# Attention exponentials moved among the last row maxima, and delta-rule decays reordered, in a two-layer kernel on eight cores

## The edit

In layer 0 the first half of the row maxima is turned and copied in turn 11 (before: 12), and GpSimd's split of it stands behind its eighth expert product (before: behind its twelfth). The 12 exponentials of the first four heads are placed in turns 16 to 19 of the loop and behind it, each with its causal masking (`keep`) a little later, and the score banks are assigned anew. The tables of layer 1 are asked for on the sync engine's queue, once the first half of the maxima has come back, ahead of the second half's write. In layer 1 the last query projections (`qkv`, 6) go ahead of the first expert tile, `gam` is cut into four, the later two broadcast reads of `Gam` wait for the earlier two, the last two `prepk` go ahead of part of `taps` and of `rows` and `gpick`, and the value projections all use bank 4, so that `sub` no longer waits for ScalarE's reading of bank 5.

```diff
--- before.py
+++ after.py
@@ -38,7 +38,7 @@
 KROWS = KINDS * HD
 NU = 40
 MBANK = [(0, 4, 6, 2)[u % 4] for u in range(NU)]
-SBANK = [((1, 3, 0, 2, 4)[n % 5] if n < 36 else (3, 0, 2, 1)[n % 4]) for n in range(48)]
+SBANK = [(1, 3)[n % 2] if n < 8 else (0, 4, 1, 3, 2)[(n - 8) % 5] if n < 36 else (3, 0, 2, 1)[n % 4] for n in range(48)]
 SPOS = (0, 6, 2, 8, 4, 10)
 MROWS = KROWS + 3
 EPS0, EPS1 = 1e-5, 1e-6
@@ -137,13 +137,16 @@
         if v >= 5:
             order.append(("wbd", down))
             down += 1
-        order += {13: [("setup",)], 9: [("maxneg", 0)], 12: [("maxT", 0), ("maxrows", 0)]}.get(v, [])
-    order += [("wbd", down), ("wbd", down + 1), ("maxneg", 1)]
+        order += {8: [("maxrows", 0)], 9: [("maxneg", 0)], 11: [("maxT", 0), ("maxact", 0)]}.get(v, [])
+        if v >= 16:
+            order += [("exp", 0, 2 * (v - 16)), ("exp", 0, 2 * (v - 16) + 1)] + ([("keep", 0, 2 * (v - 17) + 1)] if v > 16 else [])
+    order += [("wbd", down), ("exp", 0, 8), ("exp", 0, 9), ("wbd", down + 1), ("maxneg", 1), ("keep", 0, 7), ("keep", 0, 9), ("maxT", 1)]
+    order += [("exp", 0, 10), ("exp", 0, 11), ("keep", 0, 11), ("maxact", 1), ("maxrows", 1), ("pv", 0, 0)]
     down += 2
-    for g in range(NQ):
+    for g in range(1, NQ):
 
         last = g == NQ - 1
-        fill = {0: [("pv", g - 1, 1)] if g else [], 1: [("pv", g - 1, 3), ("pv", g - 1, 2)] if g else [("maxT", 1), ("maxrows", 1)],
+        fill = {0: [("pv", g - 1, 1)], 1: [("pv", g - 1, 3), ("pv", g - 1, 2)],
                 3: [("nd",)] if last else [], 4: [("pv", g, 0)], 5: [("rep",), ("pv", g, 1)] if last else []}
         for j in range(6):
             order += [("exp", g, 2 * j), ("exp", g, 2 * j + 1)] + fill.get(j, [])
@@ -164,7 +167,7 @@
 PARTS = ((0, 4, 0), (4, 8, 6), (8, 12, 0), (12, 16, 2), (16, 20, 6), (20, 24, 3), (24, 28, 5), (28, 32, 6))
 HBANK = tuple(7 if f % 2 else 3 for f in range(FIRST_PART)) + (2,) * (EF * FC - FIRST_PART)
 KBANK = (7, 0, 6, 1)
-QBANK = (2, 3, 4, 5, 2, 3, 2, 5, 4, 5) + (4,) * (HV - 2)
+QBANK = (2, 3, 4, 5, 2, 3, 2, 5) + (4,) * HV
 ZBANK = (0, 7, 7, 0, 4, 5, 6, 7)
 KQBANK = (1, 0, 6, 7)
 
@@ -195,15 +198,15 @@
     order += [("gba",), ("qkv", 0), ("gab",), ("qkv", 2), ("taps", 0, (1, 2, 3)), ("gg",), ("gr",), ("cz", 0), ("silu", 0), ("sz", 0), ("qkv", 4)]
     order += [("gc",), ("taps", 2, (1,)), ("gcT",), ("low", 0), ("low", 1), ("low", 2), ("taps", 2, (2, 3)), ("ssq", 0), ("silu", 2), ("cz", 1), ("sz", 1)]
     order += [("taps", 4, (1, 2, 3)), ("ssq", 2), ("ssr", 0), ("gfe",), ("keys", 0), ("sst", 0), ("stat", 0), ("keys", 1), ("rise", 0), ("rise", 1)]
-    order += [("gam", 0), ("rise", 2), ("low", 3), ("rise", 3), ("rr", 0), ("xt0",), ("keys", 2), ("keys", 3), ("fh", 0)]
-    order += [("prepk", 0), ("prepk", 1), ("rows",), ("gpick",), ("gelu", 0), ("qkv", 6), ("fh", 1), ("gelu", 1), ("fo", 0), ("taps", 6, (1, 2, 3))]
-    order += [("fh", 2), ("fo", 1), ("fh", 3), ("gam", 1), ("gelu", 2), ("gelu", 3), ("prepk", 2), ("prepk", 3)]
-    made[:] = [4, 3]
+    order += [("gam", 0), ("gam", 1), ("rise", 2), ("low", 3), ("rise", 3), ("rr", 0), ("xt0",), ("keys", 2), ("keys", 3), ("qkv", 6), ("fh", 0)]
+    order += [("prepk", 0), ("prepk", 1), ("gam", 2), ("fh", 1), ("qv_mm", 8), ("prepk", 2), ("taps", 6, (1,)), ("gelu", 0), ("gelu", 1)]
+    order += [("fo", 0), ("fh", 2), ("fo", 1), ("fh", 3), ("gam", 3), ("prepk", 3), ("taps", 6, (2, 3)), ("gelu", 2), ("gelu", 3), ("rows",), ("gpick",)]
+    made[:] = [4, 2]
+    order += ffn_rest()
     def v_and_tiles(m):
 
         tiles = ffn(2)
-        ahead = {8: [("qv", 8), ("qv_mm", 9), ("fo", 2)], 9: [("qv_act", 9)]}.get(m, [("qv", m)])
-        return ahead + tiles[:2] + [("qvb", m), ("vtap", m)] + tiles[2:]
+        return [("qv_act" if m == 8 else "qv", m)] + tiles[:2] + [("qvb", m), ("vtap", m)] + tiles[2:]
 
     order += v_and_tiles(8) + [("statk",), ("facc", 0), ("wfT",)] + v_and_tiles(9) + [("sub", 0)]
     order += v_and_tiles(10) + v_and_tiles(11) + [("sub", 1), ("wfTc",), ("facc", 1)] + v_and_tiles(12)
@@ -476,6 +479,9 @@
                                   ).then_inc(*s[("d_m", "d_m2")[half]].up16)
 
             max_rows(0)
+            sp_.wait_ge(*s["d_m"].at(32))
+            for n in LATE:
+                sp_.dma_start(load[n], weights[n]).then_inc(*s["w_late"].up16)
             max_rows(1)
 
             def first_experts():
@@ -497,6 +503,8 @@
                 sp_.dma_start(scrg, gT).then_inc(*s["d_gs"].up16)
                 sp_.wait_ge(*s["d_gs"].at(16))
                 for c in range(NT):
+                    if c >= 2:
+                        sp_.wait_ge(*s[f"d_gr{c - 2}"].at(16))
                     part = bass.AP(tensor=scrg.tensor, offset=c * HV * P, ap=[[0, P], [1, HV * P]])
                     sp_.dma_start(Gam[:, 2 * c:2 * c + 2, :].rearrange("p a b -> p (a b)"), part).then_inc(*s[f"d_gr{c}"].up16)
 
@@ -647,8 +655,9 @@
                 if n % 24 == 0:
                     need("d_m2" if n else "d_m", 32)
                 pair = 2 * g + i // 6
-                free = (("a_sg", NPAIR), ("v_t", NPAIR), ("v_max", NU - 3), ("v_max", NU), ("v_max", NU - 2))
-                bk = [after(*(free[m] if m < 5 else ("a_p", earlier(SBANK, m) + 1)), SBANK[m]) for m in (n, n + 1)]
+                free = {1: ("a_sg", NPAIR), 3: ("v_t", NPAIR), 0: ("v_max", NU - 3), 2: ("v_max", NU), 4: ("v_max", NU - 2)}
+                past = [earlier(SBANK, m) + 1 for m in (n, n + 1)]
+                bk = [after(*(("a_p", k) if k else free[SBANK[m]]), SBANK[m]) for m, k in zip((n, n + 1), past)]
                 parts = {0: [(0, 0)], 2: [(1, 0), (3, 384)], 4: [(2, 0)]}[i % 6]
                 for kt, col in parts:
                     for hh in range(2):
@@ -774,7 +783,7 @@
 
                 def qv(m):
 
-                    need(*{8: ("v_cv", 3), 9: ("v_cv", 8), 10: ("a_vw", 1)}.get(m, ("a_vw", m - 8)))
+                    need(*{8: ("v_cv", 3)}.get(m, ("a_vw", m - 8)))
                     mm(bank[QBANK[m]][:, :], W["Wqkvz"][:, m * P:(m + 1) * P], zT, start=True, stop=True
                        ).then_inc(*s["p_qv"].up)
 
@@ -1081,11 +1090,6 @@
                 fn(V32[:, :, :, 0:HD], bank[6][:, :].rearrange("p (t h d) -> p t h d", t=NT, h=NH), ACT.Copy
                    ).then_inc(*s["a_v"].up)
 
-            def setup():
-
-                for n in LATE:
-                    act.dma_start(load[n], weights[n]).then_inc(*s["w_late"].up16)
-
             def late_setup():
                 act.wait_ge(*s["w_late"].at(16 * len(LATE)))
                 fn(neg_a[:, :], W["alog"][:], ACT.Exp).then_inc(*s["setup_a"].up)
@@ -1114,7 +1118,7 @@
                 act.wait_ge(*s["p_mT"].at(half + 1))
                 fn(nmt[32 * half:32 * half + 32], bank[5][0:32, 0:P], ACT.Copy).then_inc(*s["a_nmt"].up)
 
-            steps = {"maxrows": maxrows, "flat": flat, "latT": latT_, "fv": fv, "setup": setup, "late_setup": late_setup, "gu": gu, "exp": expo}
+            steps = {"maxact": maxrows, "flat": flat, "latT": latT_, "fv": fv, "late_setup": late_setup, "gu": gu, "exp": expo}
             for step in L0:
                 steps.get(step[0], nothing)(*step[1:])
 
@@ -1188,11 +1192,11 @@
                     act.wait_ge(*s["g_tap"].at(3 * (m - 2 * HK + 1)))
                     fn(vT[:, m - 2 * HK, :], vT[:, m - 2 * HK, :], ACT.Silu).then_inc(*s["a_vT"].up)
 
-                def gam(pair):
-                    if pair == 0:
+                def gam(c):
+                    if c == 0:
                         act.wait_ge(*s["v_gT"].at(2))
                         fn(eG.rearrange("p a b c -> p (a b c)"), bank[6][:, 128:224], ACT.Exp).then_inc(*s["a_eG"].up)
-                    for i in range(NT * pair, NT * pair + NT):
+                    for i in range(2 * c, 2 * c + 2):
                         act.wait_ge(*s["g_rise"].at(i + 1))
                         fn(Gam[:, i, :], Gam[:, i, :], ACT.Exp).then_inc(*s["a_gam"].up)
 
@@ -1675,7 +1679,7 @@
                 link(last, alone=True)
 
             steps = {"fstat": fstat, "fnorm": fnorm, "fT": fT, "flat": flat, "fq": fq, "fk": fk, "fks": fks, "froute": froute, "fw": fw,
-                     "hdt": hdt, "max": smax, "maxneg": maxneg, "exp": keep, "pv": pv, "nd": nd, "rep": rep, "nd_last": nd_last,
+                     "hdt": hdt, "max": smax, "maxneg": maxneg, "keep": keep, "exp": lambda g, j: keep(g, j) if g else None, "pv": pv, "nd": nd, "rep": rep, "nd_last": nd_last,
                      "late_setup": late_setup, "attn_out": attn_out}
             for step in L0:
                 steps.get(step[0], nothing)(*step[1:])
@@ -1839,7 +1843,6 @@
 
                     if i == 0:
                         dve.wait_ge(*s["v_nt"].at(NT))
-                        dve.wait_ge(*s["a_vw"].at(2))
                         link(v.memset(twin[:, :], 0.0))
                         link(v.memset(twin[:, 0:BS * BS:BS + 1], 1.0))
                         dve.wait_ge(*s["d_blk"].at(32))
```

## The computation

```python
# x: (8, 512, 128)
xn = layernorm(x)
x = x + L0_attn(xn) + L0_ffn(xn)
xn = layernorm(x)
x = x + L1_attn(xn) + L1_ffn(xn)

def L0_attn(x):            # 16 heads of 8, latent keys and values, rope, causal
    q, k, v = rope(x @ W_q), rope(norm(x @ W_dkv) @ W_uk), norm(x @ W_dkv) @ W_uv
    return softmax(causal(q @ k.T / sqrt(8))) @ v @ W_o

def L0_ffn(x):             # 32 experts, 4 of them per token, and a shared one
    ...

def L1_attn(x):            # gated delta rule: 4 key heads, 8 value heads of 128
    q, k, v, z = split(rms(x) @ W_qkvz)
    q, k, v = silu(causal_conv4(q, k, v))
    for t in tokens:       # S: 128 x 128 for each value head
        S = S * exp(g[t])
        S = S + outer(k[t], (v[t] - k[t] @ S) * beta[t])
        o[t] = q[t] @ S
    h = x + (rms(o) * silu(z)) @ W_out
    return h + moe(rms(h))  # 8 experts, 2 per token

def L1_ffn(x):             # 8 experts with gelu, all computed, weighted by the top 2
    ...
```

## The kernel as it stood

| what | value |
|---|---|
| profiled execution | 325.11 us; span of its slowest core 323.3 us |
| busy over the span | PE 90%, VectorE 69%, ScalarE 47%, GpSimd 34% |
| chain that ended last | PE 52%, VectorE 19%, DMA 10%, issue 7%, GpSimd 5%, ScalarE 3% |
| 48 exponentials (L1111) | 21.1 us, 538 ns each |
| tables of layer 1 on ScalarE's queue, 56 to 112 us | 3.33 MB |
| substitution (L1849, L1851) | begins at 167.6 us, last step ends at 192.6 us |
| 160 to 193 us | PE busy 32.8 of 33.0 us, ScalarE 28.0, VectorE 25.4 |

### Its profile

One profiled execution on the slowest core, in us unless ns is written; L12 is line 12 of the kernel. 1 busy time (PEld: TensorE's weight loads), 2 busy tenths in 40 slices (PEclk: granted clock), 3 DMA queues, 4 the chain that ended last, 5 costly groups with the idle time before them and its releaser, 6 DMA issues.

```text
span 323.3 us, 5350 instructions; the slowest of 8 cores (318.6 to 323.3 us)
## 1 busy us (share of the span) xinstructions
PE 290.7 (90%) x1903; PEld 185.4 (57%) x1903; DVE 222.9 (69%) x728; ACT 150.6 (47%) x280; POOL 110.3 (34%) x101
## 2 busy tenths in 40 slices
PE   6999999985888899965999984999999999999995
PEld 2443436664123554532676652668898998777763
DVE  5589898792468548759749993628998675455853
ACT  1242220110897029769388894532452535435430
POOL 3430045592200020699377884023404040401000
PEclk9999999998599999999799999599999999999999
DMA  7987378594030000623331225000000000102001
GB/s 158 316 316 198 84 172 197 156 268 149 15 124 2 0 3 1 152 108 68 42 95 60 67 65 121 12 0 2 2 0 2 4 2 0 65 2 65 2 1 32
DMA packets 19623, 25.27 MB, mean 78 GB/s; under 512 B 10004, under 2 KB 14060, under 8 KB 19340
## 3 DMA queue, kind: packets, MB, share of 16 engines
q1 hardware_dynamic: 17020, 14.18, 17.4%
q10 hardware_dynamic: 2576, 10.75, 10.7%
HBM read 21.91 MB, written 3.01 MB: 77 GB/s over the span
## 4 chain that ended last, share of the span: by engine, by line
PE 52%; DVE 19%; DMA 10%; issue 7%; POOL 5%; ACT 3%; SPq 1%; POOLq 0%; DVEq 0%; ACTq 0%
PE bank L614 4%; PE bank L540 3%; DVE bank L1851 3%; DVE arena L1849 3%; ACT arena L1111 3%; PE bank L670 3%; DMA scrm<-arena 2%; DMA arena<-scrk 2%; PE bank L601 2%; PE bank L948 2%; DVE arena L1819 2%; PE bank L606 2%; PE bank L938 2%; PE bank L909 2%; PE bank L979 2%
## 5 line engine op out<-in xcount | busy, mean ns | idle before, releaser
L991 PEld LDWEIGHTS bank<-wring,arena 128*128 128x128 f32 x256 | 34.1, 195 | 16.7 <-issue 12.3
L991 PE MATMUL bank<-wring,arena 128*128 128x128 f32 x256 | 34.5, 280 | 1.6 <-DVE arena L1819 1.4
L979 PE MATMUL bank<-arena,wring 128*128 128x512 f32 x64 | 33.5, 604 | 1.7 <-DVE arena L1819 1.3
L1339 POOL TENSOR_TENSOR arena<-arena 128x512 f32<-128x512 f32 x16 | 20.3, 1274 | 33.2 <-DMA arena<-scrw 24.8
L1273 ACT ACTIVATE arena<-bank,w_small 128x512 f32<-128x512 f32 x32 | 22.0, 690 | 20.6 <-PE bank L979 20.3
L1381 POOL TENSOR_TENSOR arena<-arena 128x511 f32<-128x511 f32 (+2 forms) x24 | 27.5, 1146 | 11.6 <-ACT arena L1184 10.3
L1610 DVE CUSTOM_DVE_ANT_0 junk<-bank,arena 128x384 f32<-128x384 f32 (+2 forms) x64 | 27.4, 486 | 5.4 <-PE bank L632 5.4
L1111 ACT ACTIVATE arena<-bank 128x512 f32<-128x512 f32 (+1 forms) x48 | 21.1, 538 | 16.5 <-PE bank L656 16.4
L1097 ACT ACTIVATE arena<-bank 128x512 f32<-128x512 f32 x17 | 10.2, 598 | 33.1 <-PE bank L601 28.4
L1184 ACT ACTIVATE arena<-bank,w_small 128x512 f32<-128x512 f32 x32 | 20.3, 691 | 4.7 <-PE bank L778 2.6
L1626 DVE TENSOR_TENSOR arena<-arena 128x256 f32<-128x256 f32 (+1 forms) x24 | 12.1, 514 | 15.0 <-ACT arena L1111 14.7
(11 more groups left out here) (309 smaller groups left out, 597.0 us busy)
## 6 DMA issues: line engine op xcount, KB each, us to landing
arena<-scrw SPq DMA_DIRECT2D x32, 128.0 KB, 3.9
wring<-in_w_last ACTq DMA_DIRECT2D x6, 512.0 KB, 3.3
arena<-scrg SPq DMA_DIRECT2D x4, 512.0 KB, 8.3
w_Wqkvz<-in_Wqkvz ACTq DMA_DIRECT2D x1, 1536.0 KB
arena<-in_gu ACTq DMA_DIRECT2D x1, 1152.0 KB, 11.1
wring<-in_w_last SPq DMA_DIRECT2D x2, 512.0 KB, 3.8
arena<-in_attn ACTq DMA_DIRECT2D x1, 848.0 KB, 13.1
arena<-scrq SPq DMA_DIRECT2D x4, 192.0 KB, 5.2
```

Of the source, the lines that this page charges most:

```text
L979: mm(bank[HBANK[f]][:, :], wring[:, e % 2, k * P:(k + 1) * P], xn1T, start=True, stop=True).then_inc(*s["p_fh"].up)
L991: last = mm(bank[o][:, t * P:(t + 1) * P], GH[:, f % 2, t * P:(t + 1) * P], wring[:, e % 2, FC * P + k * D:FC * P + (k + 1) * D], start=(f ...
```

## On the chip

The edit saved 4.0% of the run time.

The kernel is faster: ratio 0.9602 to the kernel before, 95% interval 0.9476 to 0.9728. That is 13 us of 328.1, the mean of the two runs of before that the comparison keeps (327.79 and 328.35 us); the changed kernel's took 313.04, 315.86 and 316.15. (In some executions of either kernel the cores of one die show a lower granted clock and the time is longer, so the medians of the first four executions of each, 332.56 us after and 333.94 before, are nearly alike; the ratios here leave the long executions out.) The profiled execution took 315.86 us, its slowest core 314.1.

A forecast was written before the change was run, and what follows sets the result against it. The prediction took chains of waits in layer 0 (first maxima through DRAM, ScalarE's exponentials) and layer 1 (VectorE ahead of the substitution) as the bound; 6.5 plus 3 gave 9.5 us, from 327.8 to 318 us, range 309 to 331.

The forecast's parts named there:

- 6.5 from layer 0: Layer 0, first maxima's split, DRAM trip and exponentials: 3.6 + 5.1 - 2 gives some 6.5 us gained.
- 3 from layer 1: Layer 1, earlier substitution: only 3 us counted, as PE is busy 32.8 of 33 us from 160 to 193.
- the substitution start some 5 us sooner: Layer 1, VectorE: routing weights (4.4 us) and part of the taps go behind the last decay product.
- 3.6 of idle PE: Layer 0, 72.0 to 80.2 us: PE busy 4.56 of 8.2 us, the end hanging on a small transfer.
- 5.1 of exponentials moved: Layer 0: twelve exponentials leave the stretch ScalarE bounds, where 27 instructions took 11.55 us; 5.1 us gained.
- 2 for their scores: Layer 0: score matmuls of the twelve exponentials, now inside PE's full stretch, cost about 2 us.
- the way to the other side: Layer 0: late maxima and second half's write behind tables; some 10 us, no layer 1 gain, 335 us; slower 0.06.
- The chances: Whole kernel: faster by over 2% 0.77, within 2% 0.17, slower 0.06.

## Afterwards

### Why the prediction came out right in sum and wrong in its parts

The prediction gave 318 us, 3% less, with a range of 309 to 331; the kernel took 313 to 316 us, and the gain is 4.0% (2.7 to 5.2) where 3% was forecast. That the sum came so close is luck in part. It was 9.5 us, 6.5 from layer 0 and 3 from layer 1. The traces have the parts the other way round: in the mean of the cores 4.0 us from layer 0 and 7.7 from layer 1 (5.6 - 0.4 + 2.5). The two halves run alone point the same way: layer 1's edits alone gave ratio 0.969 to the kernel before, layer 0's alone 0.986, though the two intervals (0.952 to 0.987 and 0.973 to 0.999) overlap.

**The main cause: the diagonal substitution of layer 1, a serial chain on VectorE, starts 5.7 us sooner, because the last decay product and the bank that VectorE clears for it are both ready sooner.** Counted from the end of layer 0 it starts after 49.3 us instead of 55.0 and takes the same 26.0, so that its end comes 5.6 us sooner, of 11.6 us in all in the mean of the cores. Putting the routing weights and the query taps back ahead of the last two decay products alone cost 3.1 us of that, on the wait for the diagonal blocks; putting the second value projection back into bank 5 alone cost 3.9 us, on the wait for ScalarE. With all of layer 1's edits taken out and layer 0's kept, the cost was 3.7 us: each of the two undone alone loses about what both are worth. Either one undone took the kernel from ratio 0.960 (0.948 to 0.973) to 0.983 (0.966 to 1.000) and 0.988 (0.977 to 0.999).

In layer 1 the forecast had the substitution start some 5 us sooner, and that size was right (5.7), though it named only the earlier decay products and not the bank. The step that failed is the next one, which counts only 3 us because TensorE (PE) is full: "from 160 to 193 us PE is busy for 32.8 of 33 us, so I count 3 us of it". A PE that is full over a stretch says that the stretch will not get shorter; it does not say that it cannot begin sooner, and PE had 6.1 us idle between 137 and 153 us ahead of it, waiting for the same query taps and decays. With layer 1's edits alone the substitution ended 75.2 us behind layer 0, within 0.2 us on all cores, 5.7 us earlier than before in the mean, and the way from there to the first inverse grew by only 0.4 us, so the expert tiles took back almost nothing. The forecast also had no term for what follows: TensorE, its tiles done, waits for the solved blocks to come back from DRAM, and in the kernel before its clock then fell to half on every core. Before, core 7:

```profile
200.00:204.00 4.00, 1.34 (x31) 1.30 (x32) 2.29 (x7) 0.85 (x2) 0.00 (x0) 0.69 0.55 87
204.00:208.00 4.00, 4.00 (x49) 3.40 (x46) 1.34 (x6) 2.52 (x6) 0.00 (x0) 0.50 0.02 4
```

After, core 0, the stretches behind the same wait:

```profile
192.00:196.00 4.00, 3.15 (x73) 2.79 (x74) 3.35 (x12) 2.07 (x5) 0.00 (x0) 1.00 0.31 52
196.00:200.00 4.00, 4.00 (x29) 2.24 (x27) 2.84 (x10) 3.74 (x8) 2.04 (x2) 1.00 0.00 0
```

The substitution now ends with more of PE's tiles still to come, so PE's idle time ahead of the inverses is shorter (0.85 of 4 us in the first line after, 2.66 of 4 in the first line before); on four of eight cores the clock stays at 2.4 GHz and the stage behind it, from the first inverse to the last (the state stage), takes 49.3 us, on the others it falls to 1.2 for a while and the stage takes 50.9 to 52.4 (before: 52.3 to 56.7). That is 2.5 us in the mean. Two useless matmuls in that wait, added to the changed kernel with its table loads moved later, kept the clock up on all eight cores where it had fallen on four, and all took 49.3 or 49.4 us, so the idle time is the cause of the fall; the kernel's time did not change, as the first inverse came 1.2 us later.

Layer 0 was forecast at 6.5 us: 3.6 of idle PE, 5.1 of exponentials moved, less 2 for their scores (which is 6.7). The mechanism was right: the first row maxima's way through DRAM left the chain, and PE filled the hole from 72.0 to 80.2 us. The step that failed is that the term counted as a gain was taken whole, while the forecast itself named, only as the way to the other side, that "the second half's write, queued behind the tables, holds up the third group". It did. That write of the second half of the maxima, 24 KB, took 4.39 us on the slowest core against 1.45 with layer 1's tables asked for behind it, TensorE idled, its clock fell to half, and the layer ended 4.0 us sooner in the mean instead of 8.4. With only the tables moved behind the second half, all cores reached the end of layer 0 between 101.0 and 102.8 us (changed kernel: 102.4 to 108.9) and the kernel took 0.952 of the time before. The 8.4 us are also 1.9 more than the sum, which had no term for the clock: before, it stood at 0.50 or 0.51 from 82 to 87 us on all eight cores, behind the wait for the first maxima, and with the tables moved it was 1.00 there on all eight.

The Trainium skill, "DMA: Bandwidth & Descriptors", section "Queues, rings and completion order", says that a DMA engine consumes the descriptors of one ring in order and takes turns between queues packet by packet. The trace agrees with the first part: in the changed kernel, with the tables ahead of it on the same queue, the small write took 1.83 us on a core whose DMA traffic was down to 17 GB/s before it was issued (core 1), and 4.39 us, to 84.9 us, on one whose traffic ran at 246 to 348 GB/s from 76 to 82 us (core 6). Taking turns did not bring such a write through early: in the kernel before, with the tables on the other queue, it took 7.28 us and landed at 78.0 us, when the traffic, 305 GB/s from 72.0 to 75.6 us, was down to 15 GB/s. So in these runs the order in time is what counted. The changed kernel with the tables on ScalarE's queue wasn't tried.

The chances (0.77 for faster by over 2%) stood on two terms that were both mis-sized; their errors, 2.5 us too much in layer 0 and 4.7 too little in layer 1, partly offset each other, and that was luck.

### What to carry to other kernels

When a step waits for two things, find both before crediting either: here undoing the order or the bank alone cost 3.1 and 3.9 us, and undoing both with the rest of layer 1's edits 3.7. A full engine over a stretch bounds the stretch's length and not its start, so look for idle time ahead of it before discounting an earlier feed. Bulk loads belong behind the last small transfer that something waits for: here a load moved out of the way of one round trip landed on the next, and the price was the wait plus a TensorE clock at half on six of eight cores.

### What was not expected of the hardware

Short idle times of TensorE cost more than their length here. In the changed kernel with layer 1's tables asked for only behind the second half of the maxima, TensorE of core 6 was busy for 2.08 of the 4 us up to 188 us, and the clock then stood near half until about 195 us: the state stage, from the first inverse to the last, took 52.4 us where the cores without the fall took 49.3, 3.1 us for some 2 us of idle time. The Trainium skill, "TensorE: Matmul & The Clock Gate", section "HAM oscillation — how this bites in real kernels", describes a loop in which each wait for DMA is followed by work at half clock; the granted clock of this case agrees, at 0.50 behind the wait for the second half of the maxima and 0.50 to 0.53 behind the wait for the solved blocks.
